# Text unit scanned ahead of the token mixing, weights split by direction, 14 of 48 drives made by SBUF transfer and GpSimd

**Trace summary.** The page is one execution under the profiler, slowest core; times in us unless marked ns, Lnnn a source line. Parts: engine busy times, 40 slices in busy tenths (PEclk is TensorE's granted clock), DMA queues, the critical chain, the costliest instruction groups (busy, mean ns, idle before and its releaser), DMA issues. The chain is left out here.

```text
span 278.4 us, 3286 instructions; the slowest of 8 cores (270.7 to 278.4 us)
## 1 busy us (share of the span) xinstructions
PE 248.6 (89%) x1013; PEld 93.5 (34%) x1013; DVE 210.4 (76%) x285; ACT 149.0 (54%) x244; POOL 137.3 (49%) x98
## 2 busy tenths in 40 slices
PE   7699997988788999999999999999999998387791
PEld 3442232523223333433333334333323333033350
DVE  2251480388788998999999999999999999127483
ACT  1376204124974987569743894459433544235550
POOL 3301012049575758665866586666767767502001
PEclk9968998559959999999999999999999999859595
DMA  5993000000000000000000000000000000000002
GB/s 145 272 334 127 2 0 0 1 1 0 0 2 0 0 1 2 0 0 1 2 0 0 2 0 1 0 1 2 0 2 0 0 0 1 2 0 0 0 0 59
DMA packets 4840, 6.71 MB, mean 24 GB/s; under 512 B 2292, under 2 KB 2420, under 8 KB 4824
## 3 DMA queue, kind: packets, MB, share of 16 engines
q1 hardware_dynamic: 4000, 5.51, 6.7%
q10 hardware_dynamic: 824, 1.00, 1.2%
HBM read 6.11 MB, written 0.39 MB: 23 GB/s over the span
## 5 line engine op out<-in xcount | busy, mean ns | idle before, releaser
L451 ACT ACTIVATE psum<-psum,a_neg 128x512 f32<-128x512 f32 x96 | 60.3, 658 | 61.2 <-PE psum L573 59.8
L573 PE MATMUL psum<-delta,pick 32*128 32x512 f32 x192 | 78.6, 656 | 0.0
L320 POOL TENSOR_TENSOR front<-states,c_all 128x1024 f32<-128x1024 f32 x24 | 56.4, 2352 | 38.9 <-DVE states L977 22.6
L573 PE MATMUL psum<-du,pick 32*128 32x512 f32 x192 | 67.2, 664 | 4.2 <-DVE states L960 2.4
L320 POOL TENSOR_TENSOR front<-gamma,c_all 128x1024 f32<-128x1024 f32 x24 | 56.4, 2352 | 28.8 <-DVE gamma L977 28.8
L960 DVE TENSOR_TENSOR states<-psum,b_all 128x1024 f32<-128x1024 f32 x48 | 57.8, 1204 | 14.2 <-PE psum L573 12.7
L977 DVE TENSOR_TENSOR_SCAN states<-psum,states 128x512 f32<-128x512 f32 x48 | 57.8, 1246 | 2.6 <-ACT psum L451 2.6
L977 DVE TENSOR_TENSOR_SCAN gamma<-psum,gamma,states 128x512 f32<-128x512 f32 x32 | 39.2, 1265 | 0.5 <-ACT psum L451 0.5
L573 PEld LDWEIGHTS psum<-delta,pick 32*128 32x128 f32 x192 | 24.2, 188 | 33.5 <-issue 33.2
L573 PEld LDWEIGHTS psum<-du,pick 32*128 32x128 f32 x192 | 24.8, 192 | 19.4 <-issue 19.4
L573 PE MATMUL psum<-front,ssm_weights 128*32 128x512 f32 x192 | 27.5, 624 | 2.7 <-POOL front L320 2.7
(11 more groups left out here) (113 smaller groups left out, 254.4 us busy)
## 6 DMA issues: line engine op xcount, KB each, us to landing
gamma<-in_gamma_t SPq DMA_DIRECT2D x8, 512.0 KB, 14.4
ssm_weights<-in_pack_ssm ACTq DMA_DIRECT2D x1, 708.0 KB, 12.7
front<-in_first SPq DMA_DIRECT2D x1, 504.0 KB, 5.3
ffn_weights<-in_pack_ffn SPq DMA_DIRECT2D x1, 391.5 KB, 13.0
out<-x_rms SPq DMA_DIRECT2D x1, 256.0 KB, 2.7
mix_weights<-in_pack_mix ACTq DMA_DIRECT2D x1, 128.5 KB, 8.7
resid<-in_txt ACTq DMA_DIRECT2D x1, 128.0 KB, 7.4
out<-x_rms SPq DMA_DIRECT2D x1, 128.0 KB, 2.8
```

The lines of the kernel that those rows point to most:

```text
L320: g_.tensor_tensor(y_part[:, J % 4, :, :], h[d][:, 2 * j:2 * j + 2, :], c_all[:, u % 2, :].rearrange("p (o t) -> p o t", o=1).to_broadcast ...
L451: a.activation(o[:, :], o[:, :], ACT.Exp, scale=a_neg[:, n:n + 1]).then_inc(decay_done, 1)
L573: return t_.matmul(o, lhsT, rhs, start=start, stop=stop, **kw)
```

**Old kernel.**

- median of 3: 281.37 us
- profiled execution: 280.29 us, span of the slowest core 278.4 us
- PE busy: 248.6 us (89%)
- DVE busy: 210.4 us (76%)
- ACT busy: 149.0 us (54%)
- POOL busy: 137.3 us (49%)
- DMA moved: 6.71 MB

**Computes.**

```python
# token mixing, image tokens x (8, 1024, 64)
q, k, v = x @ Wq + bq, x @ Wk + bk, x @ Wv + bv
retained = einsum(d_gamma * (q @ k.T), v)            # gamma (1024, 1024)
y = retained @ Wo + bo; y = where(y >= 0, y, a * y)
h = concatenate([y, txt], axis=1)                    # (8, 1536, 64)
# two-way state space block on x = layernorm(h); bwd on the flipped sequence
def mixer(x):                                        # 128 channels, 16 states each
    xh, z = split(rmsnorm(x) @ in_proj.T)
    xc = silu(conv4(xh) + conv_b)
    dt, B, C = split(xc @ x_proj.T)
    delta = softplus(dt @ dt_w.T + dt_b)
    dA, dBu = exp(delta * A), delta * B * xc         # decay, drive
    hs = scan(h = dA * h + dBu)                      # along the sequence
    return ((hs * C).sum(states) + xc * D) * silu(z) @ out_proj.T
h = h + (mixer_fw(x) + x) + (mixer_bw(x) + x)
# router takes the top half of the tokens less one; MLP 64-256-64 (gelu) on those
h = h + ffn(layernorm(h)) + layernorm(h)
```

**Change tried.** The pack of weights is split by direction, the backward one first, and the text is the first transfer. The backward text unit is prepared first (turn, convolution, delta, B and C); two mixes come ahead of its scans, and the other six are placed one each behind the scans of pairs 0 to 3, 6 and 7. Their scores go through the two PSUM banks of the spread delta*x, and the retained sums through the two banks that the unit itself does not yet use. The bias of the mixing's output is a small matmul and the PReLU is two ScalarE Relus and one vector operation. For 14 of the 48 pairs the spread of delta*x is no matmul but two transfers from SBUF to SBUF which copy each of eight rows to 16 partitions, and GpSimd multiplies by B in place of the vector engine; these drives have a fourth slot. The sums of the first unit's states are added at its end. Small preparations move from ScalarE to the vector engine.

```diff
+DRIVES = [(2, 4, 5, 7), (3, 6), (3, 6), (3, 6), (3, 6), (3, 6)]
+KEEP = [(), (1, 4, 6), (1, 4, 6), (1, 4, 6), range(8), range(8)]
-PACKS = [("mix", PACK_MIX, P), ("ssm", PACK_SSM, P), ...]
+PACKS = [("bw", PACK_BW, P), ("fw", PACK_FW, P), ...]
+POOL_DRIVES = [pair for u, js in enumerate(DRIVES) for pair in (PAIRS * u + j for j in js)]
+MIX_PAIRS = {0: 2, 1: 3, 2: 4, 3: 5, 6: 6, 7: 7}
+FRONT_MIXES = 2
...
 # sync engine
+            sp.dma_start(resid[:, NI:NT, :], T["txt"]...).then_inc(txt_in, 16)
             sp.dma_start(front[0:FIRST_ROWS, 0:first_w], T["first"]).then_inc(x_in, 16)
...
+            for n, J in enumerate(POOL_DRIVES):
+                u, j = divmod(J, PAIRS)
+                at_least(sp, pool_drive, n - 1)
+                sp.wait_ge(du_done, u + 1)
+                at_least(sp, scanned, 2 * (J - 3))
...
+                for i in range(2):
+                    k = 2 * j + i
+                    rows = 32 * (k % NSTRIP) + 8 * (k // NSTRIP)
+                    sp.dma_start(slot(J)[:, i, :],
+                                 du[rows:rows + 8, u % 2, :].rearrange("m (o t) -> m o t", o=1).to_broadcast([8, NS, CH]))\
+                        .then_inc(u_in[n % 2], 16)
 # GpSimd
+            def pool_drive_pair(J):
+                u = J // PAIRS
+                n = by_pool(J)
+                pool.wait_ge(u_in[n % 2], 32 * (n // 2 + 1))
+                pool.wait_ge(b_copied, u + 1)
+                g_.tensor_tensor(slot(J), slot(J), b_all[:, u % 2, :]...to_broadcast([P, 2, CH]),
+                                 ALU.mult).then_inc(pool_drive, 1)
...
                     c_product(u, j)
...
+                    if pair(u, j) + 4 in POOL_DRIVES:
+                        pool_drive_pair(pair(u, j) + 4)
 # TensorE
             def score(p):
-                at_least(pe, sc_mixed, p - 1)
+                at_least(pe, sc_mixed, p)
+                if p < FRONT_MIXES:
+                    to = 2
+                else:
+                    to = DU_BANK
+                    J = next(k for k, q in MIX_PAIRS.items() if q == p)
+                    pe.wait_ge(drive_done, by_vector(min(J, 6) + 2))
...
             def spread_du(J, i):
+                if J in POOL_DRIVES:
+                    return
...
+                if J - 2 in MIX_PAIRS and J - 2 <= max(MIX_PAIRS):
+                    pe.wait_ge(sc_mixed, MIX_PAIRS[J - 2] + 1)
...
             for J in range(END):
                 u, j = divmod(J, PAIRS)
+                if J < 6:
+                    if J in MIX_PAIRS:
+                        score(MIX_PAIRS[J])
+                    if j in (3, 4, 5):
+                        keep_clock(J + 2)
+                    for i in range(2):
+                        spread_delta(J + 2, i)
+                    for i in range(2):
+                        spread_du(J + 2, i)
+                    if J in MIX_PAIRS:
+                        retain(MIX_PAIRS[J])
+                    if j == 0:
+                        queries(1)
+                    if j == 2:
+                        mixer_out(0)
+                    if j == 4:
+                        turn(0)
+                        conv_x(1)
+                    continue
+                if J == 6:
+                    score(6)
+                    raw_delta(1)
+                    retain(6)
+                    score(7)
+                    b_rows(1)
...
+                if J == 7:
+                    c_rows(1)
+                    retain(7)
+                    conv_z(1)
...
+                    skip(0)
+                    sums(0, 2)
...
 # vector engine
             for J in range(END):
-                if J + 1 < END:
+                if J + 1 < END and J > 7:
                     products(J + 1)
-                scans(J)
+                scan(J, 0)
+                if J < 7:
+                    products(J + 1)
+                scan(J, 1)
+                if J in MIX_PAIRS:
+                    mix(MIX_PAIRS[J])
```

More of the change, by code:

```diff
@@ L101, in build @@
         resid = sb("resid", [P, NT, DM])
-        front = sb("front", [P, 4 * 2 * CH + L])
+        front = sb("front", [P, width(PACK_FIRST) + 2 * TI + 4 * CH])
         first_w = width(PACK_FIRST)
@@ L145, in build, with y_part, slot @@
         drive = drive.rearrange("p (s i t) -> p s i t", s=3, i=2)
+        def y_part(J):
+            if J in (4, 5):
+                return (xc, sz)[J - 4][:, 0, CH:3 * CH].rearrange("p (i t) -> p i t", i=2)
+            return y_ring[:, J % 4, :, :]
+        def slot(J):
+            return u_extra if J % 4 == 3 else drive[:, J % 4, :, :]
         y_gate = sb("y_gate", [P, CH])
@@ L237, in needs, with by_vector, by_pool, wait_drives @@
             return max(chunk_ready(x) for x in (c, other) if 0 <= x < NC)
-        TURN_BANK = {2: 5, 0: 7, 1: 7}
+        def by_vector(J):
+            return sum(1 for k in range(J) if k not in POOL_DRIVES)
+        def by_pool(J):
+            return sum(1 for k in range(J) if k in POOL_DRIVES)
+        def wait_drives(eng, J):
+            at_least(eng, drive_done, by_vector(J))
+            at_least(eng, pool_drive, by_pool(J))
         COMPARE_ORDER = [*range(TC, NT), *range(TC)]
-        PRELU_OPS, COEF_OPS, COEF3_OPS = 3, 6, 5
+        COEF_OPS, COEF3_OPS = 4, 5
         DL_BANK, DU_BANK, Y_BANK, SIDE = 0, 4, bank[6], bank[7]
+        TURN = {2: bank[5], 0: Y_BANK, 1: SIDE}
+        RETAINED = [Y_BANK, SIDE]
+        Q_BANK = [bank[0], SIDE]
+        Z_BANK = [SIDE, Y_BANK] + [SIDE] * (NU - 2)
+        X_BANK = [bank[1], Y_BANK] + [SIDE] * (NU - 2)
+        RAW_BANK = [bank[5], Y_BANK] + [SIDE] * (NU - 2)
+        B_BANK = [SIDE, Y_BANK] + [SIDE] * (NU - 2)
+        C_BANK = [SIDE, Y_BANK] + [SIDE] * (NU - 2)
         LAST_OUT = bank[5]
@@ L336, in _ @@
-                    if j == 3 and u + 1 < NU:
-                        delta_x(u + 1)
+                        for J in range(2, 4):
+                            if J in POOL_DRIVES:
+                                pool_drive_pair(J)
+                    if pair(u, j) + 4 in POOL_DRIVES:
+                        pool_drive_pair(pair(u, j) + 4)
             coefficients3(1)
@@ L505, in _ @@
                 for j in range(PAIRS):
-                    if u == 0 and j == 2:
-                        rms_rows(1)
                     if pair(u, j) + 2 < NU * PAIRS:
                         decays(pair(u, j) + 2)
-                    if u + 1 < NU:
-                        late = 1 if u == 0 else 0
-                        if j == late:
+                    if u == 0:
+                        if j == 0:
+                            queries(1)
+                        if j == 1:
+                            retained(0)
+                            relus(0)
+                        if j == 2:
+                            rms_rows(0)
+                        if j == 4:
+                            normed(0)
+                        if j == 5:
+                            session(1)
+                            softplus(1)
+                            b_copy(1)
+                        if j == 6:
+                            c_copy(1)
+                            z_copy(1)
+                        if j == 7:
+                            residual_rows(2)
+                    elif u == 1:
+                        if j == 0:
+                            retained(1)
+                            relus(1)
+                        if j == 1:
+                            rms_rows(1)
+                            normed(1)
+                        if j == 2:
+                            z_copy(2)
+                            session(2)
+                        if j == 3:
+                            softplus(2)
+                        if j == 4:
+                            b_copy(2)
+                            residual_rows(0)
+                        if j == 5:
+                            c_copy(2)
+                            residual_rows(1)
+                        if j == 7:
+                            z_copy(3)
+                    elif u + 1 < NU:
+                        if j == 0:
@@ L718, in _ @@
             pe.wait_ge(fills, 1)
-            for _ in range(3):
+            for _ in range(WARM):
                 mm(SIDE[:, :], y_gate[:, 0:P], y_gate[:, :])
@@ L722, in _, with keys, queries @@
             pe.wait_ge(fills, 2)
-            for i in range(2):
+            def keys(i):
                 mm(bank[2 + i][:, :], W["w_kk"], x_t[:, cols(i)]).then_inc(k_mm, 1)
-                mm(bank[i][:, :], W["w_qq"], x_t[:, cols(i)]).then_inc(q_mm, 1)
+            def queries(i):
+                at_least(pe, c_copied, i)
+                mm(Q_BANK[i][:, :], W["w_qq"], x_t[:, cols(i)]).then_inc(q_mm, 1)
+            prepare_delta()
+            keys(0)
+            queries(0)
+            pe.wait_ge(bw_in, 16)
+            turn(2)
+            keys(1)
+            pe.wait_ge(k_copied, 2)
+            pe.wait_ge(q_copied, 1)
+            conv_x(0)
+            score(0)
+            raw_delta(0)
```

(34 more changed lines are left out.)

546 lines of the change are left out of this document (298 added, 248 removed).

**After the run.** Change in run time: +18.5%.

The changed kernel takes 333.25 us (median of 4, 330.57 to 334.68) against 280.7 us of the kernel before in the same session: ratio 1.185, 95% interval 1.176 to 1.195. The profiled execution took 332.72 us, with a span of 330.9 us on its slowest core. In some executions the cores of one die run at a lower granted clock and take some per cent longer, so ratios compare only executions free of that.

A forecast was written before the change was run, and what follows sets the result against it. The prediction took the vector engine's scans to bound the kernel: 281.4 - 29 (front) + 7.3 (mixes) - 16.9 (products) + 9 (new waits) = 251.8, less some 2 us of old waits, 250 us; range 241 to 261.

The forecast's parts named there:

- GpSimd's work is less than the vector engine's, so it should follow.: GpSimd, all units: 62 operations, 146 us, plus some 18 us small work, below the vector engine's sum; no time added.
- The front: Before the first scan: text unit waits only for backward weights and two mixes; first scan near 27 us, 29 us earlier.
- 8 us of new waits in the first unit and 1 us at the borders.: First unit: scores, mix and drive's spread share one bank pair at low clock, +8 us; unit borders +1 us.
- The scans of the vector engine bound the stretch.: From first to last scan, 180.4 us, the vector engine's scans bound the time; the 42 us behind stay.
- the vector engine's 7.3 us: Between the scans: six mixes of 1222 ns now run on the vector engine, +7.3 us.
- the mixing's round through one pair of banks: First unit, the weak place: scores, mix and drive's spread take turns in one bank pair; 8 us of new waits.
- Fourteen products leave the vector engine, -16.9 us.: Vector engine, all units: 14 drive products of 1.20 us go to GpSimd, -16.9 us.
- The other side: First two units: TensorE clock stays 0.50, pairs take 99 us, not 54; kernel near 295 us; slower by over 1%: 0.03.

**Why the prediction of 250 us was wrong.**

**The main cause, which the sum did not hold.** The change makes 14 of 48 drives by two transfers from SBUF to SBUF and a product on GpSimd each. The forecast priced the product (2.35 us, measured 2.345) and put the transfer at nothing, without a reason. It isn't free: each transfer copies eight neighbouring partitions to 128, a pair's two ran at about 50 GB/s, and in the profile after GpSimd starts 12.6 us behind their issue. With the same transfers reading all 128 partitions, the same bytes written, the kernel took 283.3 us instead of 333.3, and they landed in 2.5 us. These 50.0 us make the slowdown: without them the change comes within 1 to 2% of the kernel before. Of the 83 us between the forecast of 250 and the result they are the larger part; the other 33 are in the steps below.

The Trainium skill's page "SBUF — State Buffer", section "Door 1: The DMA port swizzle", says that a transfer is bounded by how many of the 16 ports its partitions reach, 27.2 GB/s each, that four neighbours share a port and that rows 32 apart lie on the same one. By it the two times eight rows of a pair reach two ports, an estimate of 54 GB/s; the trace's 50 GB/s agrees. The Trainium skill's page "DMA: Bandwidth & Descriptors", section "Why a DMA increments its semaphore by 16 and not by 1", says that a transfer runs on the largest number of engines, up to 16, that divides the slowest dimension of both sides, here eight; the DMA engines' busy share of 4 tenths agrees with at most half of them at work, and so do eight small packets per transfer against sixteen with the straight copies. No run here varies one without the other. But for the same bytes the slow transfers took 37.7% of the sixteen engines' time in a window of 26 us against 10.7%, so fewer engines alone do not account for it.

**"GpSimd's work is less than the vector engine's, so it should follow."** This compared sums of busy time, and the sum came true (168 us busy), but GpSimd takes its work in order. It waited 66.6 us for transfers, with up to three ready C products (the multiplications by C) behind the wait; TensorE had the sums of those products in its order ahead of the next spread, and the vector engine waited for the decays in the end. A transfer could start only when the pair four earlier was scanned and its slot free, and GpSimd's product stood right behind that pair's C product, so GpSimd waited for the whole of it. With only that product placed two pairs later the kernel took 307.9 us, 25 us less, though the transfers were as slow. So about half of their cost was the order on GpSimd.

**The front.** The first scan was put at 27 us, 29 us earlier; it came at 26.75 us. This step was right, by an estimate and not by a sum of rows.

**"8 us of new waits in the first unit and 1 us at the borders."** This term was badly undersized. Units 0 and 1 (the first two of the six, eight pairs each) took 64.1 us before and 113.5 after; with the fast transfers they still took 94.0. With no transfers at all they took 104.6 us and the kernel 293.6 us, 5% slower than before, though its scans began 31 us earlier. So the 29 us of the front were lost again in the first two units, transfers or not. Most of it lies where unit 0 gives way to unit 1: without transfers the scans of pairs 6, 7 and 8 are 10.7, 14.6 and 11.6 us apart, against 4.3, 3.4 and 3.4 before.

**"The scans of the vector engine bound the stretch."** That was read from 110 to 140 us, where the vector engine was busy for 29.72 of 30 us, and it does not hold in unit 0. Up to the end of unit 0 TensorE was busy for 78.7 of 90.4 us before and, with no transfers, for 75.1 of 84.1 us. So nearly the same work had to pass, and unit 0 ended 6.3 us earlier, not 29. From 66.2 to 84.1 us TensorE was busy for 17.6 of 17.9 us, with the scores and retentions of the last two mixes and the set-up of unit 1 (delta, B and C, gate), while the vector engine was busy for 8.05. The forecast gave the six mixes the vector engine's 7.3 us and did not add up TensorE's work in the unit. This is a reading of the traces: no run took work off TensorE at an unchanged clock.

The runs on it leave the shares open. The prediction blamed in advance the mixing's round through one pair of banks. With those six mixes left out the kernel without transfers took 294.9 us instead of 293.6, but the clock over unit 0 fell from 0.91 to 0.65 and TensorE's busy time stayed at 54 us, so the mixes are not needed for the loss and are not shown to be free. With the next unit's norm taken from the text instead of the mixing it took 292.9 us. The place of unit 1's set-up matters: in the kernel before, its convolution stood ahead of the first pair, now all of it stands at pairs 4 to 7 of unit 0. With mixes and that dependency both taken out, moving the set-up to the first six pairs brought the kernel from 298.1 to 286.6 us and pairs 6 to 8 from 41.2 to 23.2 us. TensorE's clock rose from 0.57 to 0.99 from 59 to 84 us with it, so this bounds the place's share from above. More fillers raised the clock from 0.80 to 0.93 there and changed nothing (294.2 us), but took 2.3 us more of TensorE themselves, so they don't clear the clock. How much of the loss that is left in unit 1, which takes 42 us even with the early set-up against 29.5 before, is the set-up of unit 2 and how much the low clock (0.79 from 84 to 108 us), stays open.

**"Fourteen products leave the vector engine, -16.9 us."** Its busy time fell by 11.9 us, as other small work came to it, and not all of it became time. Between the kernel without transfers (293.6 us) and the one with fast transfers (283.3 us) lie 10.3 us for 14 drives. Units 2 to 5, where the forecast took eight products or 9.6 us away, lasted 116.5 us with the fast transfers against 116.4 before: units 3 to 5 gained 4.6 us together, and unit 2 lost as much.

**The other side.** It was put at 295 us, through a clock of 0.50 in the first two units. The clock was 0.85 and 0.82 over them, and the kernel slower than that by 38 us, by a way that was not named. A low clock did come, but not as low; the unpriced transfers did most. The range of 241 to 261 us was far too narrow for a sum whose largest new operation had no row.

**What to carry to other kernels.**

A new kind of operation needs a duration before it enters a sum: here none of the rows of before was a transfer from SBUF to SBUF out of a few partitions, and the 12.6 us from issue to use decided the outcome. Where an engine works in order, ask what ready work stands behind each new wait, and place the consumer of a slow transfer as late as its own deadline allows. When work is moved behind the start of a stage, add it up on every engine of that stage and not only on the one that binds in the steady part: here, with the transfers taken out, the first scan came 31 us earlier and the end of the first unit 6.3 us. Look at the scans on both sides of the border between stages and not at the first one.

**What the runs showed of the hardware.**

- Two SBUF to SBUF transfers of 256 KB, each out of eight partitions, ran at about 50 GB/s together with the DMA engines 4 tenths busy; out of 128 partitions the same bytes ran at up to 384 GB/s and landed in 2.5 us, in less than a third of the DMA engines' time (10.7% of 26 us against 37.7%, for four transfers).
- Work taken away from TensorE need not shorten anything: with the matmuls of six mixes left out, its granted clock over unit 0 was 0.65 instead of 0.91 and its busy time 53.55 us instead of 54.21.
- GpSimd's product of 128x1024 took 2.35 us beside vector operations in every kernel, with or without transfers, and the vector engine's products of a PSUM and an SBUF tile 1.20 to 1.21 us: no contention between these two forms shows.
